# Flamingo block: the small-expert steps moved closer together, free PSUM banks for the last partial sums, and one pair of output blocks finished by ScalarE and GpSimd

### Which function is being tuned?

```
x = x + jnp.tanh(g_xattn[0]) * _L0_xattn_ref(ctx_1024, ctx_1024, _layernorm(x, axis=-1), ...)
x = x + jnp.tanh(g_ffn[0]) * _L0_ffn_ref(_layernorm(x, axis=-1), ...)

def _L0_ffn_ref(x, router_w, expert_bias, shared_w1, shared_w2, shared_w3, routed_w1, routed_w2, routed_w3):
    ...
    shared_out = ... silu(x @ w1) * (x @ w2) @ w3
    scores = jax.nn.sigmoid(x @ router_w)
    _, top_idx = jax.lax.top_k(scores + expert_bias, 2)
    gates = ...   # the score of each chosen expert, zero elsewhere
    for w1, w2, w3, g in the 16 experts:
        acc = acc + (silu(xf @ w1) * (xf @ w2) @ w3) * g[:, None]
    return shared_out + acc
```

### What does the change do?

The banks for the products down of the dense experts are now 5, 0, 5, 0, 5, 0, 2, 7, and the very last block goes to bank 6, with a semaphore for each of the two last blocks. The pair g = 1 of the second expert is multiplied by ScalarE into `scaled` and added by GpSimd. The steps of the picked rows stand closer together in TensorE's order, the copy `pick_hidT` passes from ScalarE to VectorE, and the shared sums are added once for pairs 0 and 1 after the first expert and for pairs 2 and 3 ahead of it. The stores by SyncE keep their order.

```diff
-    Y_BANK = (5, 0)
+    Y_BANK = (5, 0, 5, 0, 5, 0, 2, 7)
+    LAST_BANK = 6
...
             for g in range(G - 1):
-                sp.wait_ge(final_ready, g + 1)
+                sp.wait_ge(final_ready[g], 1)
                 sp.dma_start(o_dram[:, twos(g), :], final[:, twos(g), :]).then_inc(stored, 16)
...
+            pool.wait_ge(sum_added, 1)
+            pool.wait_ge(scaled_ready, 1)
+            pool.tensor_tensor(final[:, 2:4, :], acc[:, 2:4, :], scaled[:, :, :], ALU.add).then_inc(final_ready[1], 1)
...
-            silu(FIRST)
             act.wait_ge(slot_hot_turned, 1)
             nc.scalar.copy(slot_hotT[:, :, :].rearrange("p b s -> p (b s)"), bank[Y_BANK[1]][0:2 * SLOTS, :]).then_inc(slot_hotT_ready, 1)
-            silu(FIRST + 1)
+            silu(FIRST)
             act.wait_ge(pick_up_done, 1)
             nc.scalar.activation(pick_silu[:, :], pick_bank[:, 0:P], ACT.Silu).then_inc(pick_silu_ready, 1)
-            act.wait_ge(pick_hid_turned, 1)
-            nc.scalar.copy(pick_hidT[:, :], pick_bank[:, 0:P]).then_inc(pick_hidT_ready, 1)
-            silu(FIRST + 2)
-            silu(FIRST + 3)
+            silu(FIRST + 1)
             act.wait_ge(pick_yT_done, 1)
             nc.scalar.copy(pick_yT[:, :, :], ...).then_inc(pick_yT_ready, 1)
-            silu(SECOND)
+            silu(FIRST + 2)
             act.wait_ge(pick_y_turned, 1)
             nc.scalar.copy(pick_y[:, :], pick_bank[0:2 * SLOTS, 0:D]).then_inc(pick_y_ready, 1)
-            for k in range(SECOND + 1, CHUNKS):
+            for k in range(FIRST + 3, CHUNKS):
                 silu(k)
 
-            act.wait_ge(final_ready, G)
+            act.wait_ge(dense_gate_ready, 1)
+            act.wait_ge(down_done, SECOND + 2)
+            for i in range(2):
+                last = nc.scalar.mul(scaled[:, i, :], bank[Y_BANK[SECOND + 1 - FIRST]][:, i * D:(i + 1) * D], dense_gate[:, B + 2 + i:B + 3 + i])
+            last.then_inc(scaled_ready, 1)
+
+            act.wait_ge(final_ready[G - 1], 1)
             act.dma_start(o_dram[:, B - 1, :], final[:, B - 1, :]).then_inc(stored, 16)
...
+            def copy_pick_hid():
+                dve.wait_ge(pick_hid_turned, 1)
+                nc.vector.tensor_copy(pick_hidT[:, :], pick_bank[:, 0:P]).then_inc(pick_hidT_ready, 1)
...
             def dense_down(n, g):
                 k = (FIRST, SECOND)[n] + g
                 pe.wait_ge(hid_ready, k + 1)
-                if n == 1 and g >= 2:
-                    pe.wait_ge(final_ready, g - 1)
-                elif k >= FIRST + 2:
+                if FIRST + 2 <= k < SECOND + 2:
                     pe.wait_ge(acc_ready, 2 * (k - FIRST - 1))
-                dst = bank[Y_BANK[k % 2]]
-                for i in range(2):
+                for i in range(2):
+                    dst = bank[LAST_BANK if k == CHUNKS - 1 and i == 1 else Y_BANK[k - FIRST]]
...
+                    if i == 0 and k == CHUNKS - 1:
+                        last.then_inc(half_done, 1)
                 last.then_inc(down_done, 1)
```

VectorE's order:

```diff
             share(FIRST)
+            hide_picked()
+            copy_pick_hid()
+            share(FIRST + 1)
             count_pairs()
-            share(FIRST + 1)
-            hide_picked()
+            add_first(0)
             share(FIRST + 2)
-            add_first(0)
+            add_first(1)
+            add_summed(0)
+            add_summed(1)
             share(FIRST + 3)
-            add_first(1)
+            share(SECOND)
             add_first(2)
-            share(SECOND)
             share(SECOND + 1)
             add_first(3)
-            add_summed(0)
-            add_summed(1)
             share(SECOND + 2)
             add_second(0)
             share(SECOND + 3)
-            for g in range(1, G):
+            for g in range(2, G):
                 add_second(g)
```

TensorE's order:

```diff
             gather_picked()
-            dense_up(0, 0)
+            share_down(14)
             turn_picked()
             turn_slots()
-            share_down(14)
-            dense_up(0, 1)
+            dense_up(0, 0)
             pick_up()
             share_down(15)
-            dense_up(0, 2)
+            dense_up(0, 1)
             turn_pick_hid()
             dense_down(0, 0)
-            dense_up(0, 3)
             pick_down()
+            dense_up(0, 2)
+            turn_pick_y()
             pe.wait_ge(slot_hotT_ready, 1)
             dense_down(0, 1)
+            return_picked()
+            dense_up(0, 3)
             dense_up(1, 0)
-            turn_pick_y()
             dense_down(0, 2)
             dense_up(1, 1)
             dense_down(0, 3)
-            return_picked()
             dense_up(1, 2)
             dense_down(1, 0)
             dense_up(1, 3)
             dense_down(1, 1)
+            pe.wait_ge(pick_y_ready, 1)
             dense_down(1, 2)
             dense_down(1, 3)
```

More of the change, by code:

```diff
@@ L169, in flamingo_block @@
         final = sb("final", [P, B, D])
+        scaled = sb("scaled", [P, 2, D])
         rest_w = sb("rest_w", [P, 3 * P])
@@ L265, in flamingo_block @@
         down_done = sem("down_done")
+        half_done = sem("half_done")
         acc_ready = sem("acc_ready")
-        final_ready = sem("final_ready")
+        sum_added = sem("sum_added")
+        dense_gate_ready = sem("dense_gate_ready")
+        scaled_ready = sem("scaled_ready")
+        final_ready = [sem(f"final_ready{g}") for g in range(G)]
         last_ready = sem("last_ready")
@@ L702, in hide_picked @@
                                                ALU.mult, ALU.mult).then_inc(pick_hid_ready, 1)
+            def copy_pick_hid():
+                dve.wait_ge(pick_hid_turned, 1)
+                nc.vector.tensor_copy(pick_hidT[:, :], pick_bank[:, 0:P]).then_inc(pick_hidT_ready, 1)
             def gate_dense():
                 dve.wait_ge(dense_part_ready, DENSE)
-                step(nc.vector.reduce_sum(dense_gate[:, :], dense_part[:, :, :, :].rearrange("p i b e -> p (i b) e"), AX))
+                nc.vector.reduce_sum(dense_gate[:, :], dense_part[:, :, :, :].rearrange("p i b e -> p (i b) e"), AX).then_inc(dense_gate_ready, 1)
+                dve.wait_ge(dense_gate_ready, 1)
             def share(k):
@@ L717, in add_first @@
                 dve.wait_ge(down_done, k + 1)
+                if g >= 2:
+                    dve.wait_ge(sum_added, 2)
                 for i in range(2):
                     b = 2 * g + i
-                    nc.vector.scalar_tensor_tensor(acc[:, b, :], bank[Y_BANK[k % 2]][:, i * D:(i + 1) * D], dense_gate[:, b:b + 1], x2[:, b, :],
+                    base = x2 if g < 2 else acc
+                    nc.vector.scalar_tensor_tensor(acc[:, b, :], bank[Y_BANK[k - FIRST]][:, i * D:(i + 1) * D], dense_gate[:, b:b + 1], base[:, b, :],
                                                    ALU.mult, ALU.add).then_inc(acc_ready, 1)
@@ L725, in add_summed @@
                 dve.wait_ge(pick_returned, 1)
-                dve.wait_ge(acc_ready, 4 * (t + 1))
+                if t == 0:
+                    dve.wait_ge(acc_ready, 4)
+                base = (acc, x2)[t]
                 nc.vector.scalar_tensor_tensor(acc[:, 4 * t:4 * t + 4, :].rearrange("p b d -> p (b d)"), bank[SUM_BANK[t]][:, :], tanh_g[:, 1:2],
-                                               acc[:, 4 * t:4 * t + 4, :].rearrange("p b d -> p (b d)"), ALU.mult, ALU.add).then_inc(acc_ready, 1)
+                                               base[:, 4 * t:4 * t + 4, :].rearrange("p b d -> p (b d)"), ALU.mult, ALU.add).then_inc(sum_added, 1)
             def add_second(g):
                 k = SECOND + g
-                dve.wait_ge(down_done, k + 1)
-                dve.wait_ge(acc_ready, B + g // 2 + 1)
+                if g < 2:
+                    dve.wait_ge(sum_added, 1)
+                else:
+                    dve.wait_ge(acc_ready, 2 * (g + 1))
                 for i in range(2):
                     b = 2 * g + i
-                    last = nc.vector.scalar_tensor_tensor(final[:, b, :], bank[Y_BANK[k % 2]][:, i * D:(i + 1) * D],
+                    if b == B - 2:
+                        dve.wait_ge(half_done, 1)
+                    else:
+                        dve.wait_ge(down_done, k + 1)
+                    src = bank[LAST_BANK if b == B - 1 else Y_BANK[k - FIRST]]
+                    last = nc.vector.scalar_tensor_tensor(final[:, b, :], src[:, i * D:(i + 1) * D],
                                                           dense_gate[:, B + b:B + b + 1], acc[:, b, :], ALU.mult, ALU.add)
@@ L739, in add_second @@
                         last.then_inc(last_ready, 1)
-                last.then_inc(final_ready, 1)
+                last.then_inc(final_ready[g], 1)
             moments_x(0)
@@ L1148, in _ @@
             with pe.If(pairs > SLOTS):
-                pe.wait_ge(final_ready, G)
+                for g in range(G):
+                    pe.wait_ge(final_ready[g], 1)
                 with pe.Fori(0, E) as e:
```

### What did one profiled run look like?

The page is one execution under the profiler, slowest core; times in us unless marked ns, Lnnn a source line. Parts: engine busy times, 40 slices in busy tenths (PEclk is TensorE's granted clock), DMA queues, the critical chain, the costliest instruction groups (busy, mean ns, idle before and its releaser), DMA issues.

```text
span 59.9 us, 1224 instructions
## 1 busy us (share of the span) xinstructions
PE 54.8 (91%) x367; PEld 45.6 (76%) x367; DVE 38.9 (65%) x164; ACT 23.9 (40%) x73; POOL 20.9 (35%) x50
## 2 busy tenths in 40 slices
PE   4996799999999999999999999999999999999520
PEld 1355496967989999998499999886868998989400
DVE  0028879999894979442179899666922664787940
ACT  0532656884899542226533213221641413213000
POOL 4404048998965979990020238020000000000000
PEclk9999999999999999999999999999999999999999
DMA  0698991000000000000000000469500000000263
GB/s 0 141 280 245 349 385 57 0 0 0 0 16 0 0 0 0 0 0 0 5 0 0 0 0 11 128 182 299 185 0 0 0 0 11 0 0 5 88 175 88
DMA packets 4695, 3.97 MB, mean 66 GB/s; under 512 B 336, under 2 KB 4560, under 8 KB 4688
## 3 DMA queue, kind: packets, MB, share of 16 engines
q1 hardware_dynamic: 4112, 3.47, 18.4%
q10 hardware_dynamic: 576, 0.41, 2.8%
HBM read 3.36 MB, written 0.52 MB: 65 GB/s over the span
## 4 chain that ended last, share of the span: by engine, by line
PE 69%; DVE 12%; DMA 9%; SPq 3%; issue 2%; ACT 1%; DVEq 0%
PE bank L919 18%; PE bank L920 17%; PE bank L933 13%; DMA x_sb<-in_x_dram 9%; PE bank L950 5%; DVE xn L589 3%; DVE stats L573 2%; PE bank L891 2%; PE bank L1018 2%; DVE final L736 2%; SPq L300 2%; SPq L299 2%; PE bank L897 1%; PE bank L1002 1%; DVE neg_max L606 1%
## 5 line engine op out<-in xcount | busy, mean ns | idle before, releaser
L483 ACT ACTIVATE silu_t<-bank 128x256 f32<-128x256 f32 x24 | 9.2, 384 | 20.0 <-PE bank L920 19.1
L712 DVE TENSOR_TENSOR hid<-silu_t,bank 128x256 f32<-128x256 f32 x24 | 10.0, 419 | 9.3 <-ACT silu_t L483 6.1
L933 PEld LDWEIGHTS bank<-shared_sb,hid 128*128 128x128 f32 x64 | 9.2, 191 | 1.5 <-issue 0.8
L933 PE MATMUL bank<-shared_sb,hid 128*128 128x128 f32 x64 | 10.1, 281 | 0.0
L919 PE MATMUL bank<-x2nT,shared_sb 128*128 128x256 f32 x32 | 9.6, 383 | 0.0
L920 PE MATMUL bank<-x2nT,shared_sb 128*128 128x256 f32 x32 | 9.5, 379 | 0.0
L920 PEld LDWEIGHTS bank<-x2nT,shared_sb 128*128 128x128 f32 x32 | 6.1, 190 | 0.8
L950 PE MATMUL bank<-tile_w,hid 128*128 128x128 f32 x32 | 4.9, 280 | 0.6 <-DVE final L736 0.6
L950 PEld LDWEIGHTS bank<-tile_w,hid 128*128 128x128 f32 x32 | 4.4, 191 | 1.1 <-DVE hid L712 0.8
L573 DVE BATCH_NORM_STATS2 stats<-x_sb 128x6 f32<-128x128 f32 x8 | 1.9, 284 | 4.8 <-DMA x_sb<-in_x_dram 4.8
L919 PE MATMUL bank<-x2nT,tile_w 128*128 128x256 f32 x16 | 5.0, 393 | 0.0
(11 more groups left out here) (147 smaller groups left out, 96.4 us busy)
## 6 DMA issues: line engine op xcount, KB each, us to landing
tile_w<-in_routed_w_dram SPq DMA_DIRECT2D x6, 192.0 KB, 3.4
shared_sb<-in_shared_w_dram SPq DMA_DIRECT2D x1, 768.0 KB, 7.1
out_dram<-final SPq DMA_DIRECT2D x3, 128.0 KB, 1.9
x_sb<-in_x_dram SPq DMA_DIRECT2D x2, 128.0 KB, 4.2
ctx_sb<-in_ctx_dram SPq DMA_DIRECT2D x2, 128.0 KB, 4.2
x_sb<-in_x_dram SPq DMA_DIRECT2D x1, 256.0 KB, 5.4
ctx_sb<-in_ctx_dram SPq DMA_DIRECT2D x1, 256.0 KB, 5.8
params<-in_attn_params_dram ACTq DMA_DIRECT2D x1, 201.0 KB, 3.0
```

What stands on the lines that cost most here:

```text
L483: nc.scalar.activation(silu_t[:, k % 3, :], bank[UP_BANK[k % 3]][:, 0:256], ACT.Silu).then_inc(silu_ready, 1)
L712: nc.vector.tensor_tensor(hid[:, k % 3, :], silu_t[:, k % 3, :], bank[UP_BANK[k % 3]][:, 256:512], ALU.mult)\
L933: last = nc.tensor.matmul(dst[:, c * P:(c + 1) * P], hid[:, k % 3, i * P:(i + 1) * P], w3s[:, j, :], start=(j == 0 and c == 0), stop=(j == ...
```

### What were the times without the change?

| what | value |
|---|---|
| median of three runs | 61.35 us (61.03 to 61.56) |
| the profiled execution | 61.72 us, its span 59.9 us |
| granted TensorE clock | 0.998 |
| TensorE matmul busy | 54.8 us, 91% |
| VectorE, ScalarE, GpSimd busy | 38.9, 23.9, 20.9 us |
| share of the chain that ended last | PE 69%, DVE 12%, DMA 9% |
| TensorE busy from 40.00 to 55.00 us | 15.00 us of 15.00 |

### Faster or slower?

New time over old: 1.0323, so slower.

The changed kernel took 63.47 us, median of four runs (62.98 to 63.82), against 61.45 us before (61.03 to 61.86): a ratio of 1.0323, 95% interval 1.0216 to 1.0431. It is slower by 2.0 us. Timed once more in a later session, the same kernel came out at a ratio of 1.0159 (1.0082 to 1.0236).

The account below looks back on a forecast made before the run. The prediction took TensorE as the limit where the change acts. Waits of 0.5 us less 0.1 us won in the tail, taken as +0.35 us since small waits may hide, gave 61.7 us, range 60.9 to 62.3.

Parts of the forecast that it names:

- TensorE is the limit, and any new wait ahead of the end is lost: Where the change acts, TensorE was busy for all of 40 to 55 us; its work stays, so new waits lose time.
- A wait of about 0.35 us: Up step of the picked rows, one up product earlier near 43.0 us, waits about 0.35 us for weights landing until 43.3.
- 0.1 us each for the two copies with one down product to hide in: Copies of turned hidden rows and picked outputs have one down product (0.45 us) to hide in: about 0.1 us lost each.
- 0.7 us won on VectorE: At the end, free banks and dropping pair 1 let VectorE finish at 57.2 us against about 57.9 before.
- The stores take most of it back, leaving 0.1 us: At the end, SyncE's stores in the old order go out at 57.0, 57.45 and 57.9 us; tail wins about 0.1 us.
- The other side: Weights in time, stores of pairs 1 and 2 early: full 0.7 us won, 60.7 us; faster by over 1% given 0.15.

### Why was the prediction wrong?

**The main cause.** TensorE stands idle at the up step of the picked rows, since the change puts this step ahead of the landing of its weights. In the traced execution of the changed kernel it waited 1.66 us there, of 2.1 us by which that execution's span is longer. With the same weights loaded early and nothing else changed the trace shows no wait, and the ratio to the kernel before was 1.0116 (1.0067 to 1.0164) instead of 1.0323 (1.0216 to 1.0431); with the step put 1.25 us later and the loads untouched there was no wait either, and the ratio was 1.0116 (1.0071 to 1.0161).

The wait is not a constant. The traces with the step in its new place show 1.66, 1.07, 0.73, 0.48 and 0 us, a mean of 0.8. The step comes 6.3 us after the first issue of these loads (6.25 in the trace without a wait), and it could start from at most 6.25 to as late as 7.97 us after it. In the old place, 7.1 to 7.2 us after it, two traces show 0 and 0.21 us.

How large a share of the 2.0 us the wait has outside the traced execution is open. The same kernel timed later gave a ratio of 1.0159 (1.0082 to 1.0236), which overlaps with 1.0116. The four runs behind it had spans of 60.4 us on average, against 60.2 in the kernel with the step later: by this estimate the wait was worth about 0.2 us there, and the longer tail (0.6 us) and the small waits (0.3 us) were the larger part. That the three untraced runs of the first measurement (62.98 to 63.72 us) were long by this wait was not shown.

**TensorE is the limit, and any new wait ahead of the end is lost.** This held. Its work was 54.8 us before and after, and the 2.05 us by which the stretch from the gather to the last SiLU grew in the changed kernel's trace are 1.66 us of wait for weights and 0.39 us of small waits.

**"A wait of about 0.35 us" for weights that land at 43.3 us.** This is the step that failed. The mechanism was right, and so was the place: seen from the gather, the step came 2.96 us behind it, where 2.85 was forecast. The size was not; it was 1.66 us. First, 43.3 us was the end of the traffic in the trace before, and the landing came 0.4 us later, at 43.7 (in the changed kernel's trace 43.7 and 44.10); with it the forecast wait would have been about 0.75 us. Second, one trace was taken for the duration of a load that is not the same from run to run: from the first issue to the landing of the last load it was 6.9 us in the trace before (36.80 to 43.7) and 7.84 in that of the changed kernel (36.26 to 44.10), which is the other 0.9 us. Part of this is in the issue itself: one of the six issues by SyncE took 1.2 to 1.8 us in most traces (1.30 before, 1.70 after) and all took 0.33 to 0.36 in the two with the quickest loads. What holds that issue up was not looked into.

**0.1 us each for the two copies with one down product to hide in.** Too small: four kernels without a wait for weights needed 15.22 to 15.23 us from the gather to the last SiLU against 14.90 before, so 0.33 us in all, and those with the wait 0.39 to 0.40. By the starts in the trace with early weights and pair 1 on VectorE, about 0.2 us of it are lost around the step down and the rest at the step that returns the rows, which waited 0.25 us for its copy.

**0.7 us won on VectorE.** This held: VectorE ended 2.0 us behind its last hidden product before and 1.26 us after.

**The stores take most of it back, leaving 0.1 us.** The sign of this term was wrong. By the forecast's own times the last store went out at 57.9 us against 57.91 before, which leaves nothing to win and not 0.1. In fact they take back more than all: the tail, from the last SiLU to the end of the span, grew from 4.85 to 5.44 us. Pair 1 was forecast ready about 1.0 us behind the last hidden product and was 1.5 us behind it (57.40 to 58.91): the multiplications took 0.62 us and the addition 0.72, as priced to within 0.1, but between the end of the one (57.69) and the start of the other (58.19) lie 0.5 us of handover from ScalarE to GpSimd, where the forecast had left some 0.15 us in all beyond the two operations. SyncE, which stores in the order of the pairs, issued pair 1 only then, and pair 2 and block 6 behind it, 0.45 to 0.49 us each. With pair 1 back on VectorE the tail was 4.63 us although VectorE had more to do, and with pair 1 merely stored last 4.95 us. The Trainium skill's page "GPSIMD Engine Reference", section "4.1 Engine selection", advises VectorE for an elementwise add and calls GpSimd about twice as slow for two inputs. The trace agrees on the advice, not on the size: GpSimd's 0.72 us for the pair stand against 0.60 us in which VectorE does multiplication and addition together; the handover and the queue of stores cost more than the slower add.

**Do the terms add up?** With both the weights early and pair 1 on VectorE the kernel took 61.27 us, ratio 0.9987 (0.9943 to 1.0031), against 1.0159 (1.0082 to 1.0236) for the whole change in the same session: 0.3 us of small waits against a tail 0.2 us shorter. Nothing else of the change costs time that these runs can show, the sums in another order included. Of the 1.0 us between the two, the tail is 0.8 to 0.9 by the traces (5.49 against 4.62 us). On average over the traces the change costs 0.8 us of wait (0.1 in the old place), 0.6 us of tail and 0.3 to 0.4 us of small waits, some 1.6 us. The two measurements, 2.0 and 1.0 us, stand on either side.

**The other side,** weights there in time and stores out early for 60.7 us, did not come. The nearest to it is the kernel with pair 1 stored last, whose traced execution had no wait for weights: it took 61.66 us, with the 0.33 us of small waits and a tail of 4.95 us against 4.85 before. A kernel with early weights and this order of stores was not run. The free banks by themselves gave 0.9969 (0.9921 to 1.0018), a gain of 0.2 us that is not settled. The last issue came 0.4 us earlier there, but the last store took 1.8 us to land instead of 1.6.

### What carries over to other kernels?

Before a step is moved ahead of where it stood, look for what arrives just before it: a step that never waited may have had 0.2 us to spare, as here, and the end of the traffic is not yet the landing. Take the spread of a load's duration from several traces, not its value in one. When work passes to an idle engine, price the handover, and see in which order the queue behind it waits: a result that nobody needs soon can hold up all those that are ready.

### What did the runs show of the hardware?

- From the first issue to the landing of the last load, the same 1.2 MB (six of 192 KB) took 6.9 us in the trace before and 7.84 in the changed kernel's. The load allowed the step that waits for it to start 6.80, 7.05, 7.39, 7.39 and 7.97 us after its first issue in five traces, and no later than 6.25 us in a sixth. In four of the six a single issue on SyncE's queue took 1.77, 1.70, 1.23 and 1.21 us where the others took 0.33.
- From the end of the traffic to the landing of a load into SBUF: 0.4 us (43.7 to 44.10).
- From ScalarE's end to GpSimd's start: 0.5 us (57.69 to 58.19), where VectorE's last hidden product started 0.04 us after ScalarE's SiLU ended (56.94 to 56.98). The chain of waits of the kernel after splits it, with 0.42 us in which GpSimd waited for nothing that the profile shows:

```profile
57.07 0.63 ACT scaled L559 x2
57.70 0.02 issue
57.73 0.02 POOLq L438
57.74 0.42 issue
58.16 0.75 POOLq L57
```

- Back to back, the stores on SyncE's queue took 0.45 to 0.49 us each, and the last one of 64 KB 0.49 us to issue where it had taken 0.34 us before.
- The last block's store of 64 KB on ScalarE's queue took 1.6 to 1.7 us from issue to landing in the six traces where SyncE's nearest issue stood 0.24 us or more away, and 1.8, 1.8, 1.9 and 2.2 us in the four where it stood within 0.1 us. That the nearness is the reason was not tested.
